# Denominators of linear attention laid out by head and row half, k projected ahead of q, and the orders on VectorE and GpSimd changed

## What was changed

The denominators come out as 128 rows (two halves of the block's rows by two halves of the heads by 8 heads by 4 equal copies) by 256 tokens, from 4 matmuls with the ones block as the loaded weight and `qk_sum` as the moving operand, in place of 8 with `qk_sum` loaded. VectorE inverts 256 columns in place of 64. `widen_den` is gone: `spread_den` multiplies the inverse by a constant pattern `head_rows`. At the start k is projected ahead of q, and k is turned ahead of the first tile. On VectorE the layer norm of the next front, the y norm, the first sum of k and the moments of `ln2` change places; on GpSimd `ln2` goes ahead of the state and the residual add behind it. GpSimd adds the halves of q for the third and fourth block.

```diff
-        den = sb("den", [P, TB, H])
-        den_inv = sb("den_inv", [P, TB, H])
-        den_wide = sb("den_wide", [P, BPB, TB, D])
+        den = sb("den", [P, BLK // 2])
+        den_inv = sb("den_inv", [P, BLK // 2])
+        head_rows = sb("head_rows", [P, KH, P])
...
-            for m in (1, 0, 2):
+            for m in range(3):
...
+            sp.dma_start(w_oT[:], w_o_t.rearrange("(a p) d -> p a d", p=P)).then_inc(o_loaded, 16)
...
                         inv_std("ln3", T)
                     if T >= 3:
                         inv_std("fin", T - 2)
-                        add_residual(T - 3)
+                    inv_std("ln2", T + 1)
                     if T >= 2:
                         ffn_inv_std(T - 2)
                     if t < TPB - 1:
                         pl.tensor_tensor(state[:, 0], state[:, 1], state_add[:, 1], ALU.add).then_inc(state_mid, 1)
                         reached(pool, state_mid, batch * (TPB - 1) + t + 1)
                         pl.tensor_tensor(state[:, 1], state[:, 0], state_add[:, 0], ALU.add).then_inc(state_ready, 1)
-                    inv_std("ln2", T + 1)
+                    if T >= 3:
+                        add_residual(T - 3)
+                    if has_front(t, last) and T > TB and T % TB == 2:
+                        nblk = T // TB + 1
+                        reached(pool, kq_exp, nblk * 2 + 2)
+                        pl.tensor_tensor(qT[:, nblk % BPB], kq_pos[:, KH:2 * KH], kq_neg[:, KH:2 * KH],
+                                         ALU.add).then_inc(q_ready, 1)
                     if first and t == 1:
                         pool.wait_ge(tern_ready, 4)
...
-
-            def widen_den(blk, b, rest):
-
-
-                reached(act, den_inv_ready, blk + 1)
-                tiles = slice(1, TB) if rest else slice(0, 1)
-                copy(den_wide[:, b, tiles].rearrange("p r (h c) -> p (r h) c", c=HD),
-                     den_inv[:, tiles].rearrange("p r h -> p (r h)").unsqueeze(2).to_broadcast(
-                         [P, (TB - 1) * H if rest else H, HD])).then_inc(den_wide_ready, 1)
...
-            for i, (m, bank) in enumerate(((2, bank_s[0]), (3, bank_s[1]), (0, bank_s[2]), (1, bank_x[0]))):
+            for i, (m, bank) in enumerate(((0, bank_s[0]), (1, bank_s[1]), (2, bank_s[2]), (3, bank_x[0]))):
...
-                    if r == 0 and T:
-                        widen_den(g, g % BPB, False)
                     if T >= 2:
                         gelu_half(0, T - 2)
                         gelu_half(1, T - 2)
-                    if r == 0 and T:
-                        widen_den(g, g % BPB, True)
-                    if T >= 2:
-                        square_sum(T - 2)
                     if first and t == 0:
-                        k_tok_out(0, bank_x[1], 0, 0)
-                        k_tok_out(1, bank_g1, 0, 0)
-                        act.wait_ge(k_ready, 1)
+                        k_tok_out(1, bank_x[0], 0, 0)
                         w_o_means()
-                        abs_sums(0, fc_nat, fc_loaded, w_projT[:].rearrange("p c d -> p (c d)"))
-                        widen_den(0, 0, False)
-                        widen_den(0, 0, True)
                     reached(act, den_spread, T + 1)
                     reached(act, oT_ready, T)
                     copy(den_rows[:].rearrange("p a t -> p (a t)"), bank_g1[:, D:D + KH * P]).then_inc(den_rows_ready, 1)
                     if T:
                         x1T_hi_out(T - 1)
+                    if T >= 2:
+                        square_sum(T - 2)
                     if early:
                         if r == 1:
                             kq_out_exp(0, bank_g0, blk)
...
                     if early:
                         if r == 0:
+                            abs_sums(0, fc_nat, fc_loaded, w_projT[:].rearrange("p c d -> p (c d)"))
...
+            for s in range(2):
+                own = slice(s * SUB, (s + 1) * SUB)
+                op = ve_.tensor_copy(head_rows[own].rearrange("p a (h c) -> p a h c", c=HD),
+                                     ident[own, own].rearrange("p (a h f) -> p a h f", a=KH, f=4)[:, :, :, 0].unsqueeze(3)
+                                     .to_broadcast([SUB, KH, HH, HD]))
+            op.then_inc(head_rows_ready, 1)
             dve.wait_ge(consts_ready, 2)
...
                 reached(dve, den_done, blk + 1)
-                ve_.tensor_scalar(den[:].rearrange("p r h -> p (r h)"), bank[:, 0:TB * H], DEN_FLOOR, None,
-                                  ALU.max).then_inc(den_read, 1)
+                ve_.tensor_scalar(den[:], bank[:, 0:BLK // 2], DEN_FLOOR, None, ALU.max).then_inc(den_read, 1)
             def den_invert(blk):
                 reached(dve, den_read, blk + 1)
-                reached(dve, den_wide_ready, 2 * blk)
                 ve_.reciprocal(den_inv[:], den[:]).then_inc(den_inv_ready, 1)
...
             dve.wait_ge(kq_halved, KH)
+            ve_.scalar_tensor_tensor(kT[:, 0], kq_neg[:, 0:KH], 1.0, kq_pos[:, 0:KH],
+                                     ALU.min, ALU.add).then_inc(k_ready, 1)
+            sum_k(0, 0, 0)
+            sum_k(1, 0, 0)
+            dve.wait_ge(kq_exp, 2)
+            dve.wait_ge(kq_halved, 2 * KH)
...
             op.then_inc(q_par_ready, 1)
-            for pair in range(2):
-                first_normalised(1, pair)
-            dve.wait_ge(kq_exp, 2)
-            dve.wait_ge(kq_halved, 2 * KH)
-            ve_.scalar_tensor_tensor(kT[:, 0], kq_neg[:, 0:KH], 1.0, kq_pos[:, 0:KH],
-                                     ALU.min, ALU.add).then_inc(k_ready, 1)
-            sum_k(0, 0, 0)
-            sum_k(1, 0, 0)
+            multiply_qk(0, 0)
             mask(0)
-            multiply_qk(0, 0)
-            read_kv(state[:, 1], bank_g0[:, 0:KH * 2 * HD].rearrange("p (a c) -> p a c", a=KH), 1)
+            read_kv(state[:, 1], bank_x[1][:, 0:KH * 2 * HD].rearrange("p (a c) -> p a c", a=KH), 1)
             def ahead_moments(t):
...
                     if after_front:
                         mask(T)
+                    if not last and T:
+                        normalised("ln1", xn[:, b, r], x_all[:, TPB + t], t + 1).then_inc(xn_ready, 1)
                     if T >= 2:
                         hid_mean(T - 2)
                         for half in range(2):
                             centre_half(half, T - 2)
-                    if T >= 3:
-                        normalise_y(T - 3)
                     if first and t == 0:
-                        den_floor(bank_x[0], 0)
+                        den_floor(bank_g0, 0)
                         den_invert(0)
                         dve.wait_ge(w_o_mean_ready, 1)
                         for a in range(KH):
                             op = ve_.tensor_scalar(w_oT[:, a], w_oT[:, a], w_o_mean[:, a:a + 1], None, ALU.add)
                         op.then_inc(w_o_ready, 1)
-                        cuts(0, bank_x[1])
-                        below_cut(0, 0, fc_nat)
+                        for pair in range(2):
+                            first_normalised(1, pair)
+                        ahead_moments(0)
                     if first and t == 1:
                         above_cut(0, 1, fc_nat, fc_flat)
                         cuts(1, bank_x[0])
                         below_cut(1, 0, proj_nat)
                     if T:
                         split_x1T(T - 1)
-                    if front and r == 2:
-                        sum_k(0, nblk, nb)
-
-
                     reached(dve, num_done, T + 1)
                     reached(dve, den_rows_ready, T + 1)
                     ve_.tensor_tensor(oT[:].rearrange("p a (s t) -> p s a t", s=2),
                             read_kv(state_add[:], kv_out.rearrange("p s (a c) -> p s a c", a=KH), T + 2)
                         else:
                             read_kv(state[:, 1], kv_out[:, 0].rearrange("p (a c) -> p a c", a=KH), T + 2)
-                    if first and t == 0:
-                        above_cut(0, 0, fc_nat, fc_flat)
                     if first and t == 1:
                         above_cut(1, 0, proj_nat, proj_flat)
                     if T >= 2:
                         for half in range(2):
                             split_uT(half, T - 2)
-                    if not last:
-                        normalised("ln1", xn[:, b, r], x_all[:, TPB + t], t + 1).then_inc(xn_ready, 1)
+                    reached(dve, wo_done, T + 1)
+                    moments("ln2", bank_g1[:, 0:D], T + 1)
+                    if T >= 2:
+                        ffn_variance(T - 2)
                     if first and t == 0:
+                        normalised("ln1", xn[:, b, r], x_all[:, TPB], 1).then_inc(xn_ready, 1)
+                        cuts(0, bank_g0)
+                        ternary(0, 0, fc_nat, fc_flat)
                         below_cut(0, 1, fc_nat)
                     if first and t == 1:
                         ternary(1, 1, proj_nat, proj_flat)
-                    if T >= 2:
```

(90 more changed lines are left out.)

## The computation

```python
def layernorm(x, eps=1e-5):                      # x is (16, 1024, 256)
    m = jnp.mean(x, -1, keepdims=True); v = jnp.var(x, -1, keepdims=True)
    return (x - m) / jnp.sqrt(v + eps)

def attention(x):                                # 16 heads of 16 columns
    q, k, v = (heads(x @ W.T) for W in (Wq, Wk, Wv))
    q, k = elu(q) + 1, elu(k) + 1
    kv_cumsum = cumsum(einsum('blhd,blhe->blhde', k, v), axis=1)
    out = einsum('blhd,blhde->blhe', q, kv_cumsum)
    denom = clip(einsum('blhd,blhd->blh', q, cumsum(k, axis=1)), 1e-6, None)
    return (out / denom[..., None]).reshape(B, L, 256) @ Wo.T

def ffn(x):                                      # 256 -> 1024 -> 256, weights cut to -1, 0, 1
    h = gelu(x @ absmean(W_fc).T)
    return layernorm_with_weights(h, ln_w, ln_b) @ absmean(W_proj).T

x = x + layernorm(attention(layernorm(x)))
x = x + layernorm(ffn(layernorm(x)))
```

## The kernel as it stood

| what | value |
|---|---|
| time, median of three runs | 258.26 us (lowest 256.52) |
| profiled execution, own time | 256.93 us |
| its span, slowest core (core 7) | 255.3 us |
| spans of the eight cores | 253.5 to 255.3 us |
| TensorE busy | 214.1 us (84%), 3478 matmuls |
| VectorE busy | 180.8 us (71%) |
| ScalarE busy | 142.2 us (56%) |
| GpSimd busy | 112.8 us (44%) |
| mean granted TensorE clock, core 7 | 0.927 |

### Its profile

The page is one execution under the profiler, slowest core; times in us unless marked ns, Lnnn a source line. Parts: engine busy times, 40 slices in busy tenths (PEclk is TensorE's granted clock), DMA queues, the critical chain, the costliest instruction groups (busy, mean ns, idle before and its releaser), DMA issues.

```text
span 255.3 us, 9496 instructions; the slowest of 8 cores (253.5 to 255.3 us)
## 1 busy us (share of the span) xinstructions
PE 214.1 (84%) x3478; PEld 177.6 (70%) x3478; DVE 180.8 (71%) x419; ACT 142.2 (56%) x293; POOL 112.8 (44%) x211
## 2 busy tenths in 40 slices
PE   0598787989797999997988999996959898998980
PEld 0477666758676888886867787975848687776760
DVE  6749478762978766677896756579675678777774
ACT  2448453368449194878076665795371825535560
POOL 4220335462275335454573444453634464563233
PEclk9999655799999799999799999998897999999997
DMA  5994000000000000000000000000000000000001
GB/s 137 279 339 150 4 3 4 0 3 4 3 0 23 3 25 4 23 3 5 19 4 24 0 26 0 24 3 23 3 23 4 3 23 23 3 24 23 1 23 42
DMA packets 7197, 8.48 MB, mean 33 GB/s; under 512 B 624, under 2 KB 6768, under 8 KB 7152
## 3 DMA queue, kind: packets, MB, share of 16 engines
q1 hardware_dynamic: 6864, 7.61, 9.6%
q10 hardware_dynamic: 288, 0.26, 0.4%
HBM read 5.77 MB, written 2.10 MB: 31 GB/s over the span
## 4 chain that ended last, share of the span: by engine, by line
PE 49%; ACT 15%; issue 14%; DVE 13%; POOL 3%; DVEq 2%; DMA 1%; ACTq 1%; POOLq 0%
PE ps L1080 9%; PE ps L1218 8%; PE ps L1178 6%; PE ps L1401 5%; ACT hid_u L482 4%; PE ps L1118 4%; PE ps L1258 3%; PE ps L1282 2%; PE ps L1207 2%; PE ps L1272 2%; PE ps L1066 2%; DVE oT L982 1%; DMA x_all<-x 1%; DVE uT L840 1%; ACT hid_sq L507 1%
## 5 line engine op out<-in xcount | busy, mean ns | idle before, releaser
L1218 PE MATMUL ps<-w_projT,uT 128*128 128x256 f32 x240 | 36.6, 309 | 0.6 <-ACT uT L394 0.6
L1218 PEld LDWEIGHTS ps<-w_projT,uT 128*128 128x128 f32 x240 | 33.8, 214 | 1.6 <-issue 1.3
L330 POOL TENSOR_TENSOR ffn_rstd<-ffn_ve,minus_half 128x1 f32<-128x1 f32 x16 | 13.8, 865 | 37.3 <-DVE ffn_ve L846 37.3
L312 POOL TENSOR_TENSOR ln_ve<-ln_mv,eps_col 128x1 f32<-128x1 f32 x40 | 13.0, 324 | 38.6 <-DVE ln_mv L684 38.6
L482 ACT ACTIVATE hid_u<-ps,x_rstd 128x512 f32<-128x512 f32 x30 | 20.6, 689 | 15.3 <-PE ps L1178 14.6
L394 ACT ACTIVATE raw<-ps 128x512 f32<-128x512 f32 x16 | 9.5, 595 | 32.6 <-PE ps L1258 32.6
L1401 PE MATMUL ps<-w_oT,oT 128*128 128x256 f32 x64 | 18.6, 416 | 10.6 <-DVE oT L982 10.5
L354 POOL TENSOR_TENSOR probs<-raw,causal_sub 128x512 f32<-128x512 f32 x16 | 20.6, 1290 | 7.5 <-ACT raw L394 7.5
L833 DVE SCALAR_TENSOR_TENSOR hid_u<-hid_u,hid_neg_mean,ln_w_rows 128x512 f32<-128x512 f32 x30 | 21.3, 748 | 1.7 <-DVE hid_neg_mean L825 0.3
L840 DVE TENSOR_TENSOR uT<-ps,uT 128x512 fp32r<-128x512 f32 x30 | 19.3, 681 | 3.9 <-ACT uT L394 3.8
L1178 PE MATMUL ps<-w_fcT,x1T_hi 128*128 128x512 f32 x64 | 21.7, 421 | 0.0
(11 more groups left out here) (162 smaller groups left out, 527.8 us busy)
## 6 DMA issues: line engine op xcount, KB each, us to landing
out<-out_sb SPq DMA_DIRECT2D x16, 128.0 KB, 1.7
x_all<-x SPq DMA_DIRECT2D x3, 512.0 KB, 9.6
hid_u<-w_fc_t SPq DMA_DIRECT2D x1, 1024.0 KB, 11.7
v_pad<-w_proj_t SPq DMA_DIRECT2D x1, 1024.0 KB, 14.6
k_tok<-w_kqv_t SPq DMA_DIRECT2D x3, 256.0 KB, 5.7
ln_w_rows<-ln_w SPq DMA_DIRECT2D x1, 512.0 KB, 8.5
x_all<-x SPq DMA_DIRECT2D x2, 128.0 KB, 3.4
x_all<-x ACTq DMA_DIRECT2D x2, 128.0 KB, 3.8
```

Source lines behind the costliest of these rows:

```text
L1218: op = te.matmul(y_out(n), uT_of(n, i)[:, c * P:(c + 1) * P], w_projT[:, c], start=i == 0 and c == 0, stop=i == 1 and c == FC - 1)
```

## Measured

Run time went up by 2.2%.

The changed kernel took 263.25 us (median of 4 runs, 262.39 to 263.44), the kernel before 257.95 us beside it: a ratio of 1.0219, with a 95% interval of 1.0192 to 1.0247. It is slower clear of the noise, and the interval takes in 2%. The forecast was 251.5 us in a range of 247.5 to 256.5.

What follows compares the result with a forecast made beforehand. The prediction took TensorE, busy 84% of the span, to bound the kernel in the tiles. Its terms, 3.9 + 0.5 + 2.5 - 1, came to about 6 us less than 257.5: 251.5 us, range 247.5 to 256.5.

Steps and rivals of the forecast that it cites:

- the weight cuts land later on VectorE: At the start: of about 2 us gained by the denominators, later weight cuts on VectorE leave about 0.5 us.
- 1 us for two tiles, by a later mask: GpSimd's q add delays the mask behind it by up to 2 us in two tiles, counted as 0.5 us each.
- the overlap of the denominators' matmuls: Denominators: four narrow matmuls lie side by side and overlap, so eight pieces cost about 0.6 us at full clock.
- the gain of 3.9 us: Denominators at the three later block boundaries: 1.3 us less at each, 3.9 us in all.
- the orders in the tiles: VectorE and GpSimd orders in tiles with r = 2: 1 to 1.5 us less in each of two late ones.
- The reciprocal: VectorE's inversion of 256 columns: about 2.1 us, 1.5 more a block, and ahead of TensorE's next work at the start.
- The strongest way that the prediction named to a slower time: Matmuls don't overlap, reciprocal and GpSimd's add hold the next tiles: about 265 us; slower by over 2% given 0.05.

## Looking back

### Why the prediction was wrong

**The main cause: the order of the first tile.** Two orders of tile 0 were changed in the new kernel, and nothing else: GpSimd masks the scores ahead of the next layer norm's inverse deviation, and the first half of the first weight's cut stands ahead of the attention output again. The kernel then took 257.95 us in place of 263.25, the time of the kernel before within its interval (ratio 1.0014). The prediction had said of the start: the weight cuts land later on VectorE, so about 0.5 us of gain is left. That step failed in sign and size. It was worked out from how long operations take, not from what each in-order program waits for. The mask on GpSimd needs nothing of the inverse deviation, but stood behind it in program order, as it did before; the change had moved VectorE's moments for it behind a 1.75 us reciprocal. Scores copied at 27.14 us were masked from 33.36, where the kernel before masked them from 28.91, and TensorE waited 2.8 us. The mask ahead of the inverse deviation gave back 2.3 us by itself, and brought tile 0's x1 from 45.65 us to 42.33. The cut, which the change had put between tile 0's moments and its x1, was worth another 2.9 us, and with it back in its place x1 came at 39.84. How the 5.3 us divide between the two is uncertain by about 1.2 us; their sum is clear of the noise. That the cuts came later was in the prediction; that x1, on which TensorE then waited 4.9 us, stands right behind them was not followed.

**The second cause: GpSimd's add of q.** Putting it back on VectorE gave 2.6 us (260.62 us); the kernel before with that add alone on GpSimd rose from 257.54 to 260.35 us. The prediction gave it 1 us for two tiles, by a later mask. The term was under-sized, as each tile cost about three times that: 1.7 us in tile 7 and 1.6 in tile 11, in the mean of the eight cores. In tile 11 the way was the one predicted, made longer. The add began 0.35 us behind a scan of k on VectorE and took 3.27 us in place of 2.34, the mask came after it, and TensorE waited 2.8 us for the mask. In tile 7 the way was one that the prediction did not have. VectorE's scan of k, which began with the add, took 3.42 us in place of 1.23, and the scaling of y, for which TensorE waited 3.6 us, stands behind the scan. Where a scan was held, it ended 1.08 us after the add in both kernels. Of this the Trainium skill, SBUF — State Buffer, "Who interferes with whom", states that a VectorE instruction with two SBUF inputs contends with a GpSimd instruction that reads SBUF. The same page of the Trainium skill, "Terms", states that the lock on the shared ports is held for the full instruction and that the loser blocks fully. By these rules, the trace agrees: the scan of tile 7 reads `ones` and `kT`, and its surplus, 2.19 us, is nearly the add's 2.34; in tile 11, where the scan came first, the add was the one that lost, with 0.93 us.

**What held: the overlap of the denominators' matmuls.** Four narrow matmuls side by side were expected at about 0.6 us and took 0.67 on the chain, for 1.92 before. The Trainium skill, TensorE: Matmul & The Clock Gate, "Part 3: Packing small matmuls — row/col tiling", states that matmuls on separate tiles of the array run at once. By that, the trace agrees: eight pieces of 256 columns side by side took 0.67 us, and four such on the full array 1.03.

**What was left out: the spread.** The prediction had no term for the new multiplication that spreads the inverse, and no reason to put it at nothing. It is two f32 matmuls in place of two transposes, four pieces in the trace where there were two, and took 0.64 us on the chain for 0.22: 16 tiles by 0.42 would be 6.7 us of TensorE, against 3.75 us saved by the three later blocks. So the gain of 3.9 us had a cost against it that was not counted. Not all of the 6.7 us was paid. The old form in the changed kernel's places took 267.82 us, 4.6 more, and in the mean of the eight cores it was faster by 3.4 us in the twelve tiles that do not follow a block's denominators, and equal in three of these. In the three tiles that do follow it lost 6.2 us, of which about 3.0 us show between cores of the same granted clock; the rest came with a lower one (into the first of them 14.18 us at 1.00, 15.7 at 0.89). By these readings the form itself comes out about even; that was not measured by itself. Why the clock was lower with the old form is not settled. ScalarE's widening, which the new form does away with, was not a price worth naming: with the old form TensorE waited for it once, 1.6 us, at the start.

**What held in part: the orders in the tiles.** They were to gain 1 to 1.5 us in each of the two late tiles with the sum of k. From one attention output to the next these tiles took 1.7 and 2.1 us less (14.68 to 12.93 us and 14.70 to 12.59). But the sum of k now stands behind the attention output, so part of that only moved into the next tile. Read over both tiles, with q added on VectorE, the gain is 0.6 us for tiles 6 and 7 and 1.9 us for tiles 10 and 11, 2.4 in all with the new form of the denominators included. The sum of 2.5 us is about right, and its division over the tiles is not.

**The reciprocal** was put at 2.1 us for 256 columns, 1.5 more a block, and took 1.75, so 1.2 more. The sum had no term for this in the three later blocks, and that did no harm: TensorE waited for the inverse once, 2.6 us, at the start.

With the mask first, the cut put back and q on VectorE the kernel took 255.27 us, 0.9902 of before: the rest of the change gains 1.0%, where the prediction's terms for it, 3.9 and 2.5 us, came to 2.5%. In that kernel the attention output of tile 1 is still 2.1 us behind the kernel before, in the mean of the eight cores, and that of tile 15 is 2.0 us ahead. The strongest way that the prediction named to a slower time was half right: GpSimd's add did hold the next tile, but the matmuls' overlap did not fail, and the start, the largest cause, was in neither case. That its 265 us lies near the 263.25 measured is chance.

### What to carry to other kernels

When operations change places in engines that run in order, follow for every engine the one that stands right behind the moved work, and ask who waits for it; sums of busy time showed TensorE unchanged here while the span grew by 6.5 us. Work moved to an idle GpSimd is not free for VectorE, nor VectorE's for GpSimd: look which VectorE operations will run beside it, which of the two starts first, and what stands behind each. A prologue is worth its own check: what tile 1 had lost (5.9 us in the slowest cores, 7.5 in the mean) was mostly still lost at tile 15 (6.5 and 5.7 us). And where work moves across the mark from which tiles are measured, compare two tiles together.

### What the runs showed of the hardware that was not expected

- A scan of 512 columns beside a GpSimd add of 1024 columns took 3.42 us (1.88 us when it began 1.6 us into the add), alone 1.23; in both cases it ended 1.08 us after the add. Where the scan began 0.35 us ahead, it took 1.47 us and the add 3.27 us in place of 2.34.
- The reciprocal of 64 columns took 0.55 us and of 256 columns 1.75, so 6.2 ns a further column, where a floor of 256 columns took 0.41 us in all.
- TensorE's granted clock was lower behind the longest waits of the changed kernel. In the changed kernel the stretch from 45 to 60 us, with the wait of 4.9 us for x1 in it, had a granted clock of 0.69, where the kernel before had 0.92, so part of it ran at 1.2 GHz and not 2.4; from 30 to 45 us it was the kernel before that had less, 0.50 for 0.61. Behind the wait of 3.6 us the four pieces of Wo took 1.91 us for 1.03 to 1.10 in most tiles.
- The same work of the kernel with the old form of the denominators, the tile behind the first later block, took 14.18 us on the core that was granted 1.00 there and 15.65 to 15.72 us on the seven that were granted 0.89.
